# The down and worg products of both token halves as seven block products in place of eight, in a two-layer adapter FFN

### What is the reference?

```
x = x + ((x @ W0[adapter[b]]^T) @ (wd * block_scale)^T + bias0)
c = x @ W1^T + bias1 + ((x @ lora_A[label[b]]) @ lora_B^T) * 0.5
coeffs = softmax(((mean over tokens of c) @ Wq^T) @ keys^T / sqrt(128))   # 8 experts
h = c @ down            # 8 experts x 64 = 512 columns
out = x + c @ Worg^T + (h * coeffs) @ up
```

### What does the change do?

For c in halves c0, c1 with block rows lo (features 0-255) and hi (256-511), the four half-depth products of down and worg with both halves become seven products M1 to M7 of sums and differences. GpSimd makes the sums of weights and of c, and adds up M2 and M4. c is first stored unsplit (`raw_c`), and what is multiplied is then rounded and split as before. M2, M4 and M5 are copied from PSUM by ScalarE, M3, M1 and M7 are added by VectorE, M6 stays in the banks, where U(1) adds to it. U(0) runs last.

```diff
-            stage_g(0)
+            stage_m("M2")
+            stage_m("M4")
             stage_l(1)
             stage_c(1)
-            stage_d(0, [{KT - 1: query}, {0: scores, KT - 1: spread}, {}, {}])
-            stage_d(1)
+            stage_m("M5", {1: query, 2: scores})
+            stage_m("M3", {0: spread})
+            stage_m("M1")
+            stage_m("M7")
+            stage_m("M6")
+            stage_u(1)
             stage_u(0)
-            stage_g(1)
-            stage_u(1)
```

TensorE's new stage and its waits:

```diff
+            def free_bank(product, m):
+                if product == "M2":
...
+                elif product in ("M4", "M5", "M3"):
+                    pe.wait_ge({"M4": m2_copied, "M5": m4_copied, "M3": m5_copied}[product], m + 1)
+                else:
+                    pe.wait_ge({"M1": m3_left, "M7": m1_left, "M6": m7_left}[product], m + 1)
+            def stage_m(product, after={}):
+                pe.wait_ge(product_lo, weights_at[product])
                 for m in range(KT):
+                    free_bank(product, m)
+                    for k in range(CK):
+                        if m == 0:
+                            pe.wait_ge(acts_lo, acts_at[product, k])
+                        last = three_passes(bank[BASE_BANKS[m]][:, :], ..., k == 0, product != "M6" and k == CK - 1)
+                    last.then_inc(product_done, 1)
```

VectorE: the new operations, and its order from the second half on:

```diff
+            def leave_m3(m):
+                dve.wait_ge(product_done, product_no["M3"] + m + 1)
+                dve.wait_ge(m4_less_m5, m + 1)
+                nc.vector.tensor_tensor(evacuated("m5", m), bank[BASE_BANKS[m]][:, :], evacuated("m5", m), ALU.add)
+                dve.wait_ge(m2_taken, m + 1)
+                nc.vector.tensor_tensor(half_x1(1, m), by_batch(bank[BASE_BANKS[m]][:, :]), half_x1(1, m), ALU.add)\
+                    .then_inc(m3_left, 1)
+            def leave_m1(m):          # the same two additions, to evacuated("m4", m) and half_x1(1, m)
...
+            def leave_m7(m):
+                dve.wait_ge(product_done, product_no["M7"] + m + 1)
+                dve.wait_ge(m1_left, m + 1)
+                nc.vector.tensor_tensor(evacuated("m4", m), bank[BASE_BANKS[m]][:, :], evacuated("m4", m), ALU.add)\
+                    .then_inc(m7_left, 1)
...
-            split_weight("worg", 0, 0)
+            low_weights("M2")
             split_y(7)
-            split_weight("worg", 0, 1)
+            low_weights("M4")
+            low_weights("M5")
+            low_acts("M4", 0)
+            low_acts("M4", 1)
             for m in range(KT):
                 add_x(1, m)
                 split_x1(1, m)
             for c in range(CHUNKS):
-                split_weight("down", 0, c)
-            for c in range(CHUNKS):
-                split_weight("up", 0, c)
+                low_up(c)
+            low_weights("M3")
             split_ax(1)
...
             copy_q()
+            low_acts("M6", 0)
+            low_acts("M3", 1)
             max_of_scores()
+            low_acts("M6", 1)
+            low_weights("M1")
             diagonal_of_coeffs()
+            low_weights("M7")
+            leave_m3(0)
             copy_coeffs()
-            for h in range(HALVES):
-                for t in range(KT):
-                    split_h(h, t)
-            for h in range(HALVES):
-                add_x1(h)
+            leave_m3(1)
+            split_h(1, 0)
+            leave_m3(2)
+            split_h(1, 1)
+            leave_m3(3)
+            leave_m1(0)
+            split_h(1, 2)
+            leave_m1(1)
+            split_h(1, 3)
+            leave_m1(2)
+            leave_m1(3)
+            low_weights("M6")
+            for t in range(KT):
+                leave_m7(t)
+                split_h(0, t)
+            add_x1(1)
+            add_x1(0)
```

ScalarE's `split_h` now reads the sums in SBUF, and for half 0 waits for `m7_left` of its tile; VectorE's waits for ScalarE's:

```diff
-                act.wait_ge(group_done, g + 1)
+                act.wait_ge(m3_left if h else m7_left, t + 1)
                 for b in range(HB):
                     cols = slice(S * b, S * (b + 1))
-                    last = nc.scalar.activation(h_of[h][0][:, t, cols], bank[group_bank[g]][:, cols], ACT.Copy,
+                    last = nc.scalar.activation(h_of[h][0][:, t, cols], evacuated("m5" if h else "m4", t)[:, cols], ACT.Copy,
```

GpSimd's work, in order (5 sums of 128x1024, 26 of 128x512):

```diff
+            add_weights(sum_m2, worg0, worg1, ALU.add)
+            add_weights(sum_m5, down0, down1, ALU.add)
+            add_weights(sum_m7, down1, worg1, ALU.subtract)
+            add_weights(sum_m6, worg0, down0, ALU.subtract)
+            pool.wait_ge(product_lo, weights_at["M4"])
+            add_weights(sum_m1, down0, worg1, ALU.add)
+            pool.wait_ge(y_turned, B)
+            sum_c(("M4", 0))
+            sum_c(("M4", 1))
+            for m in range(KT):       # x1 of half 0 += M2, x1 of half 1 -= M2
...
+            for m in range(KT):       # x1 of half 0 += M4
...
+            for key in SUMMED[2:]:    # M1 0, M7 0, M1 1, M7 1, M3 0, M6 0, M3 1, M6 1
+                sum_c(key)
+            for m in range(KT):       # M4 - M5
```

More of the change, by code:

```diff
@@ L103, in adaln_ffn_program @@
     BASE_BANKS = [0, 1, 2, 4]
-    whole_tiles = [(m, BASE_BANKS[m], 0, HB) for m in range(KT)]
-    out_tiles = [whole_tiles, whole_tiles[:-1] + [(KT - 1, BASE_BANKS[-1], 0, HB // 2), (KT - 1, MISC, HB // 2, HB)]]
-    tiles_before = [0, KT]
+    LAST_BANKS = [5, 6, 7, MISC]
+    out_tiles = {1: [(m, BASE_BANKS[m], 0, HB) for m in range(KT)],
+                 0: [(m, LAST_BANKS[m], 0, HB) for m in range(KT - 1)]
+                    + [(KT - 1, LAST_BANKS[-1], 0, HB // 2), (KT - 1, BASE_BANKS[0], HB // 2, HB)]}
+    tiles_before = {1: 0, 0: KT}
+    PRODUCTS = ["M2", "M4", "M5", "M3", "M1", "M7", "M6"]
+    product_no = {p: KT * n for n, p in enumerate(PRODUCTS)}
     with ExitStack() as ctx:
@@ L150, in adaln_ffn_program @@
         worg_pair = pair("worg", [P, KT, FEAT])
-        resident = {"wd": wd_pair, "w1": w1_pair, "down": down_pair, "worg": worg_pair, "up": wd_pair}
+        resident = {"wd": wd_pair, "w1": w1_pair, "up": wd_pair}
         w0_pair = [tuple(part[:, c * CK:(c + 1) * CK, :] for part in two)
@@ L158, in adaln_ffn_program, with half_of, evacuated @@
         c_pair = pair("c", [P, KT, TOK])
-        c_of, h_of = [c_pair, y_pair], [x1_pair, c_pair]
+        c_raw = [sb(f"c_raw{h}", [P, KT, TOK]) for h in range(HALVES)]
+        h_of = [c_pair, worg_pair]
+        def half_of(two, c):
+            return tuple(part[:, c * CK:(c + 1) * CK, :] for part in two)
+        weights_of = {"M2": half_of(worg_pair, 0), "M4": half_of(worg_pair, 1),
+                      "M5": half_of(down_pair, 0), "M3": half_of(down_pair, 1),
+                      "M1": half_of(w1_pair, 0), "M7": half_of(w1_pair, 1), "M6": half_of(down_pair, 0)}
+        acts_of = {"M2": half_of(c_pair, 0), "M4": half_of(c_pair, 1),
+                   "M5": half_of(c_pair, 0), "M1": half_of(c_pair, 1),
+                   "M7": half_of(y_pair, 0), "M6": half_of(y_pair, 1), "M3": half_of(x1_pair, 0)}
+        in_slot = {key: staged[n % STAGES] for key, n in chunk_no.items() if key[0] in ("worg", "down", "up")}
+        free_slots = [staged[i] for i in range(STAGES) if all(t is not staged[i] for t in in_slot.values())]
+        assert len(free_slots) == 2
+        sum_m2, sum_m5 = free_slots
+        sum_m7, sum_m6, sum_m1 = in_slot["down", 0, 1], in_slot["worg", 0, 0], in_slot["worg", 0, 1]
+        raw_weights = {"M2": sum_m2, "M4": in_slot["worg", 0, 1], "M5": sum_m5, "M3": in_slot["down", 0, 0],
+                       "M1": sum_m1, "M7": sum_m7, "M6": sum_m6}
+        two_tiles = {"m2": free_slots, "m5": free_slots, "m4": [in_slot["up", 0, c] for c in range(CHUNKS)]}
+        def evacuated(name, m):
+            return two_tiles[name][m // 2][:, m % 2 * TOK:(m % 2 + 1) * TOK]
         lora_a_parts = sb("lora_a_parts", [P, HB // 2, KT, 4, R], F32R)
@@ L180, in adaln_ffn_program @@
         lora_b_in = [sem(f"lora_b_in{i}") for i in range(HB)]
-        out_stored = [sem(f"out_stored{i}") for i in range(sum(map(len, out_tiles)))]
+        out_stored = [sem(f"out_stored{i}") for i in range(sum(map(len, out_tiles.values())))]
         zeros_ready = sem("zeros_ready")
@@ L204, in adaln_ffn_program @@
         up_done, out_ready = sem("up_done"), sem("out_ready")
+        weights_summed, product_hi, product_lo = sem("weights_summed"), sem("product_hi"), sem("product_lo")
+        up_hi, up_lo = sem("up_hi"), sem("up_lo")
+        c_raw_ready, acts_summed = sem("c_raw_ready"), sem("acts_summed")
+        acts_hi, acts_lo = sem("acts_hi"), sem("acts_lo")
+        product_done = sem("product_done")
+        m2_copied, m4_copied, m5_copied = sem("m2_copied"), sem("m4_copied"), sem("m5_copied")
+        m3_left, m1_left, m7_left = sem("m3_left"), sem("m1_left"), sem("m7_left")
+        m2_added, m4_added, m2_taken = sem("m2_added"), sem("m4_added"), sem("m2_taken")
+        m4_less_m5, x1_second, h_lo = sem("m4_less_m5"), sem("x1_second"), sem("h_lo")
         block = ctx.enter_context(nc.Block())
@@ L228, in half_x1, with c_mean_of, act_source @@
```

(246 more changed lines are left out.)

76 lines of the change are left out of this document (55 added, 21 removed).

### Where does the old version spend its time?

The page is one execution under the profiler, slowest core; times in us unless marked ns, Lnnn a source line. Parts: engine busy times, 40 slices in busy tenths (PEclk is TensorE's granted clock), DMA queues, the critical chain, the costliest instruction groups (busy, mean ns, idle before and its releaser), DMA issues.

```text
span 157.6 us, 2104 instructions
## 1 busy us (share of the span) xinstructions
PE 151.4 (96%) x780; PEld 125.9 (80%) x780; DVE 77.0 (49%) x137; ACT 58.3 (37%) x111; POOL 8.5 (5%) x24
## 2 busy tenths in 40 slices
PE   6689999999999999999999999999999999999992
PEld 6535499889898888998889788778888888889892
DVE  0001799589997975756850364427344413000221
ACT  3002598496879526422901612036443200000000
POOL 2000002162240000000000000000000000000000
PEclk9999999999999999999999999999999999999999
DMA  2899999999977000000000000000000042200224
GB/s 70 271 330 421 408 403 405 397 399 308 402 221 244 0 0 0 4 0 0 0 0 0 4 0 0 0 0 0 4 0 0 0 125 75 67 4 0 67 67 133
DMA packets 10074, 19.03 MB, mean 121 GB/s; under 512 B 1360, under 2 KB 5456, under 8 KB 10064
## 3 DMA queue, kind: packets, MB, share of 16 engines
q1 hardware_dynamic: 8992, 17.57, 31.1%
q0 software_dynamic: 496, 1.05, 2.2%
q10 hardware_dynamic: 576, 0.27, 0.6%
HBM read 16.79 MB, written 2.10 MB: 120 GB/s over the span
## 4 chain that ended last, share of the span: by engine, by line
PE 91%; DMA 4%; SPq 2%; issue 1%; DVE 0%
PE bank L691 27%; PE bank L692 26%; PE bank L693 26%; PE bank L719 5%; DMA staged<-w 4%; PE bank L807 2%; PE bank L737 2%; PE bank L823 1%; SPq L254 1%; SPq L249 1%; PE bank L862 1%; PE bank L875 0%; DVE x L611 0%; SPq L262 0%; SPq L244 0%
## 5 line engine op out<-in xcount | busy, mean ns | idle before, releaser
L611 DVE TENSOR_TENSOR x<-bank,x 128x512 f32<-128x512 f32 (+1 forms) x9 | 5.7, 632 | 25.4 <-PE bank L693 25.4
L691 PE MATMUL bank<-y_hi,wd_hi 128*128 128x256 f32 (+1 forms) x60 | 17.8, 297 | 0.0
L692 PE MATMUL bank<-y_lo,wd_hi 128*128 128x256 f32 (+1 forms) x60 | 17.4, 290 | 0.0
L693 PE MATMUL bank<-y_hi,wd_lo 128*128 128x256 f32 (+1 forms) x60 | 17.4, 289 | 0.0
L719 PE MATMUL bank<-staged,x 128*128 128x512 f32 x24 | 11.1, 598 | 2.1 <-DMA staged<-w 2.1
L482 DVE TENSOR_TENSOR y_lo<-bank,y_hi 128x512 fp32r<-128x512 f32 x8 | 5.5, 684 | 14.5 <-ACT y_hi L349 14.5
L692 PE MATMUL bank<-x1s_lo,w_hi 128*128 128x512 f32 x32 | 12.5, 390 | 0.0
L691 PE MATMUL bank<-x1s_hi,w_hi 128*128 128x512 f32 x32 | 12.5, 390 | 0.0
L691 PEld LDWEIGHTS bank<-y_hi,wd_hi 128*128 128x128 f32 x60 | 11.4, 190 | 1.3 <-DVE y_lo L482 1.1
L693 PE MATMUL bank<-x1s_hi,w_lo 128*128 128x512 f32 x32 | 12.5, 389 | 0.0
L693 PEld LDWEIGHTS bank<-y_hi,wd_lo 128*128 128x128 f32 x60 | 11.4, 191 | 0.2
(11 more groups left out here) (116 smaller groups left out, 351.0 us busy)
## 6 DMA issues: line engine op xcount, KB each, us to landing
staged<-w SPq DMA_DIRECT2D x18, 512.0 KB, 9.1
x<-xT SPq DMA_DIRECT2D x7, 256.0 KB, 7.8
out<-x SPq DMA_DIRECT2D x7, 256.0 KB, 2.6
staged<-wd SPq DMA_DIRECT2D x2, 512.0 KB, 9.6
staged<-worg SPq DMA_DIRECT2D x2, 512.0 KB, 8.1
staged<-down SPq DMA_DIRECT2D x2, 512.0 KB, 7.8
staged<-up SPq DMA_DIRECT2D x2, 512.0 KB, 4.2
lora_a_sb<-lora_a POOLq DMA_DIRECT2D x8, 64.0 KB, 5.2
```

Source lines behind the costliest of these rows:

```text
L611: nc.vector.tensor_tensor(x1_tile, by_batch(bank[at][:, :])[:, b0:b1, :], x1_tile, ALU.add)\
L691: nc.tensor.matmul(acc, s_hi, m_hi, start=first, stop=False)
L692: nc.tensor.matmul(acc, s_hi, m_lo, start=False, stop=False)
L693: return nc.tensor.matmul(acc, s_lo, m_hi, start=False, stop=last)
```

### How fast was the old version?

| | |
|---|---|
| device time, median of 3 | 158.88 us (158.69 to 161.77) |
| profiled execution: its own time, its span | 159.25 us, 157.6 us |
| TensorE busy (matmul), share of span | 151.4 us, 96% |
| VectorE busy | 77.0 us, 49% |
| ScalarE busy | 58.3 us, 37% |
| GpSimd busy | 8.5 us, 5% |
| chain of waits, TensorE's share | 91% |
| mean granted TensorE clock | 0.998 |

### What happened to the run time?

Change in run time: +12.2%.

The changed kernel takes 179.07 us (median of 4, 178.37 to 182.19) where the kernel before took 159.32 us in the same comparison (median of 4, 158.69 to 161.77). The ratio is 1.122, 95% interval 1.115 to 1.130: slower by about 19.5 us.

The account below looks back on a forecast made before the run. TensorE was taken to bound the stage, with added work on the other engines: 158.9 - 5.5 + 3 + 4.6 + 1 = 162.0, less 1 for overlap and cheaper SBUF sources, gives 161.0 us, range 156.0 to 165.5.

Parts of the forecast that it names:

- TensorE's saving of 24 matmuls: Products of down and worg: 168 matmuls instead of 192, 24 x 0.228 = 5.5 us removed, behind the second half's C product.
- M6's chain: In M6 each tile waits for m7_left behind an h split: about 2.9 us against 1.4, three times, 4.6 us more.
- VectorE's order in M1 and M7: After M3 in-order VectorE has additions and splits to do; TensorE waits for m1_left, about 3 us to M7's end.
- The 1 us taken off: Off the 162.0 us sum: successive passes overlap by some 0.07 each, and SBUF sources may be cheaper than the bank.
- The GpSimd term: GpSimd sums at up to twice VectorE's passes: VectorE waits for M4's summed activations before its add, about 1 us more.
- the 71 of the prediction: M4's summed activations come near 71 us; VectorE stands before them instead of taking the add at 67.75.

### Why was the prediction wrong?

**The main cause of the measured outcome** is the 31 sums that the change gives to GpSimd. With these cut to 8 columns, which leaves most of each sum out and keeps all order and waits, the kernel took 161.7 us (1.015 of before) instead of 179.1 (1.122): about 17 of the 19.5 us. The prediction gave them 1 us. The forecast time of 161 us, in a range of 156.0 to 165.5, was slower than before only by some 2 us; the direction came out, the size did not. That the kernel with narrow sums landed at 161.7 is in part luck, as its terms below missed in both directions.

**TensorE's saving of 24 matmuls, 5.5 us: borne out, as far as the runs show it.** With the sums narrow and M6 freed of the h splits the kernel took 155.8 us, 0.968 of before, about 5 us less. The stretch from M2 to U was 3.8 us shorter than its counterpart before, with 1.0 us of waiting left in it; no run has the saving alone.

**M6's chain, 4.6 us: right.** The prediction had each tile of M6 wait for `leave_m7`, ScalarE's part and VectorE's part of an h split, about 2.9 us where TensorE needs 1.4. The trace has 3.1 us per tile and three waits of 1.4 us. With the four `leave_m7` put first the stretch from M2 to U was 5.5 us shorter, and 5.2 us shorter when the same was done with the sums narrow. By the timed ratios the same edit brought 5 hundredths, some 8 us, with intervals of about one hundredth to each side.

**VectorE's order in M1 and M7, 3 us: oversized.** With the GpSimd sums narrow TensorE waited 1.0 us there, and in the changed kernel itself, where the sums had held it up before, not at all.

**The 1 us taken off, for overlap and for cheaper SBUF sources: the overlap was there, the cheaper sources were not.** Four `leave_m7` in a row took 2.48 us, so each follows the last after about 0.6 instead of 0.69. Reading SBUF instead of the bank was no cheaper: VectorE's part of an h split took 1.14 us (1.12 before), ScalarE's 1.28 (1.14 before).

**The GpSimd term, "about 1 us more": the step that failed.** This step measured about 16 us: the stretch ahead of M2 was 7.2 us longer than before, and that from M2 to U 8.3 us longer than with narrow sums. The price of one sum was about what the prediction allowed (up to twice the VectorE pass): 2.40 us for 128x1024 and 1.25 for 128x512, against 1.22 and 0.69. The Trainium skill's GPSIMD Engine Reference (4.1, Engine selection) has two-input work about twice slower there, and the traces agree. What failed was that this price was carried to one consumer only, and as if GpSimd ran alone:

- *The first consumer was undersized.* M4's summed activations stand behind M1's weight sum, which waits for VectorE's low part of M4's weights and then lasts 3.3 us. TensorE waited 4.4 us for F's add instead of 1, and 0.9 us for the low part of y ahead of that. In the kernel with only the x1 additions cut to 8 columns, whose first lora stage was not late (43.8 us, 44.5 before), M4's sums ran from 71.0 to 73.5 us, close to the 71 of the prediction, TensorE waited the same 4.4 and 0.9 us, and M2 began 7.2 us later than the product in its place before. Moving M4's sums ahead of M1's weight sum cut the 4.4 us wait to 0.2 and made the kernel only about 1 to 3 us faster, because the next waits grew.
- *The later consumers were left out.* Twelve additions to x1 fill GpSimd's queue for 18.5 us ahead of the sums for M1, M7, M3 and M6, and VectorE and ScalarE take those in a fixed order with the means, the query and the coefficients. In M5 and M3 TensorE waited 1.4, 2.6 and 2.2 us; the stretch from M2 to U was 8.3 us longer than with narrow sums. With the x1 additions alone cut to 8 columns the kernel took 174.5 us.
- *The two engines shut each other out.* VectorE's busy time was 111.4 us, and 95.6 with narrow sums and the same instructions. The same load of idle sums in the kernel before, with nobody waiting for them, made it 5.3 us slower (164.1 us). The splits from SBUF went from 0.69 to as much as 2.59 us and the four-column mean from 0.23 to 1.85, while the reduction from a bank stayed at 0.68 and the adds from a bank at 0.68 to 0.75. The Trainium skill's SBUF — State Buffer (Who interferes with whom) says that a VectorE operation with two SBUF inputs contends with a GpSimd operation that reads SBUF, that one in a two-port mode contends with GpSimd, and that the later one blocks fully until the other has finished. With that rule the traces agree for the splits and for the operations with a bank among their inputs; the mean reads one SBUF tensor and was stretched like the two-port case, though no trace shows its mode.

The waits also cost clock. In the stretch of 10 us with the 4.4 us wait for F's add the mean granted clock was 0.83, and 0.90 and 0.91 in those from M5 to M7, where it was 1.00 with narrow sums. After the wait matmuls followed each other every 0.43 us for about 3.5 us instead of every 0.23, the lower of the two levels, 1.2 instead of 2.4 GHz.

**What stays open.** How the 17 us divide between the queue and the shutting out isn't settled: cutting the x1 additions relieved the queue and gained about 4 us with VectorE's busy time nearly the same, idle sums that nobody waits for cost 5.3 us in the kernel before, and the two feed each other, since a blocked sum holds the queue. Of the whole excess of 19.5 us, 16.9 are accounted for: the stretch ahead of M2 (7.2), M2 to U (8.3) and M6's chain (5.2), less what the kernel with narrow sums and the splits last gains in M2 to U (3.8). The other 2 to 3 us were not traced.

### What carries over to other kernels?

Count the work that a change hands to an engine with slack as a queue: list its operations in order with their inputs' times, and look for each consumer behind long ones that nobody needs yet. Seven products instead of eight paid 5 us only where the sums cost next to nothing and the h splits no longer stood in M6's way. GpSimd is not free beside VectorE: before giving it two-input sums in SBUF, look how much of VectorE's work reads two tensors from SBUF in the same stretch.

### What did the runs show of the hardware that was not expected?

- Size does not protect an operation: the `c_mean` of 128x4 lasted 1.85 us beside GpSimd's sum of 128x1024, eight times its 0.23. It works the other way too: a GpSimd sum of 8 columns, 0.20 us elsewhere, lasted 1.12 us beside VectorE's weight split (both at 66.9 us in the kernel with all sums narrow).
- 31 GpSimd sums in a row that take 44.5 us at their shortest durations (5 x 2.40 + 26 x 1.25) lasted 57.0 us beside the unchanged VectorE work.
- The loads of the batch labels into GpSimd's registers, which the change does not touch, took from 0.9 to 4.7 us for the first word of each, and differ between profiles. In the changed kernel's profile they put the first lora stage 4.4 us later (48.9 against 44.5), in the run with only the x1 additions narrow, which keeps the other wide sums, not at all (43.8). In the two kernels with all sums narrow the stage started at 45.0 and at 47.0, and GpSimd's first sum begins at 57.3, behind all these loads, so the width of the sums does not explain the lateness. It is taken as chance, which was not tested further.
